# Building x plus beta in device memory with accumulating transfers

### Which function is being tuned?

```python
# x: (100000, 128) f32, 25000 edges; src, dst: int32; dst is sorted
h = relu(layernorm(x))
x1 = x + L0(h)          # first graph layer, with a layer norm of its own at the end
out = x1 + L1(relu(layernorm(x1)))

def L0(h):
    m = relu(concat(h[src], h[dst], edge_attr) @ msg_W1 + msg_b1) @ msg_W2 + msg_b2
    agg = segment_sum(m, dst, 100000)
    u = relu(concat(h, agg) @ upd_W1 + upd_b1) @ upd_W2 + upd_b2
    t = h + u
    that = (t - mean(t)) * rsqrt(var(t) + eps)
    return that * ln_gamma + ln_beta
```

### What does the change do?

A table xb of 100000 x 128 floats in device memory takes the place of VectorE's addition. For each turn of eight steps SyncE first writes beta to 4096 rows of it (2 MB) from a wide copy of beta; GpSimd then issues, on its own queue, one transfer that adds the same 4096 rows of x to them; and SyncE loads the sums group by group into n_xb. The addition at line 955 is removed, and with it the wait of the x loads on that addition.

```diff
@@ -29,6 +29,8 @@
 P = 128
 TILES = 4
 GROUP = TILES * P
+WIDE = 16
+CHUNK = 8 * GROUP
 LN_EPS = 1e-5
 NO_ROW = 1 << 20
 
@@ -95,6 +97,7 @@
     NG = -(-n_nodes // GROUP)
     EG = src_cols.shape[0]
     n_edges = EG * GROUP
+    N_CHUNKS = -(-n_nodes // CHUNK)
     assert D == P and NG > 12 and EG >= 8
 
     x1_table = nc.dram_tensor("x1_scratch", [n_nodes + n_edges, D], F32, kind="Internal").ap()
@@ -107,6 +110,7 @@
     rcount_d = nc.dram_tensor("rcount_scratch", [EG, GROUP], F32, kind="Internal").ap()
     counts_d = nc.dram_tensor("counts_scratch", [2, EG, GROUP], BF16, kind="Internal").ap()
     rowidx_d = nc.dram_tensor("rowidx_scratch", [EG, P, TILES], I32, kind="Internal").ap()
+    xb_d = nc.dram_tensor("xb_scratch", [n_nodes, D], F32, kind="Internal").ap()
     carry_d = nc.dram_tensor("carry_scratch", [3, EG + 1], F32, kind="Internal").ap()
 
     ctx = ExitStack()
@@ -129,6 +133,7 @@
 
         free_b = sb("free_b", [P, 3, P])
         gamma_b, beta_b, b2b_b = (free_b[:, k, :] for k in range(3))
+        beta_wide = sb("beta_wide", [P, WIDE, P])
         msg_W1s = sb("msg_W1s", [P, 3, P])
         msg_W2s = sb("msg_W2s", [P, 1, P])
         upd_W1s = sb("upd_W1s", [P, 2, P])
@@ -227,13 +232,15 @@
 
         L = sems("lists", "idx idx_out count ends_out ends_in carry carry_out carry_in rcount rcount_out")
         W = sems("folded", "pe dve rows_in")
-        N = sems("n", "stats link var sd norms xn hT_ps hT u_ps uT d_ps t that scaled xb x1 "
+        N = sems("n", "stats link var sd norms xn hT_ps hT u_ps uT d_ps t that scaled x1 "
                       "x1n h1T_ps h1T v0_ps v1_ps v0T v1T o_ps out")
         n_x_in, n_x1_stored, n_out_stored = slot_sems("n_x_in", 4), slot_sems("n_x1_stored", 8), slot_sems("n_out_stored", 2)
         A = sems("a", "stats t_stats link var sd norms xsn xdn s_ps d_ps sT dT m_ps mT sum u_ps uT o_ps xb t that scaled new")
         a_idx_in, a_xs_in, a_xd_in, a_attr_in = (slot_sems(f"a_{w}_in", 2) for w in ("idx", "xs", "xd", "attr"))
         a_same_in, a_stored = slot_sems("a_same_in", 1), slot_sems("a_stored", 1)
         a_counts_in = sem("a_counts_in")
+        beta_in, beta_stored, x_added = map(sem, ("beta_in", "beta_stored", "x_added"))
+        n_xb_in = slot_sems("n_xb_in", 4)
         map_own_in = sem("map_own_in")
         map_set_in, map_set, map_get_in, map_got, map_stored = (
             slot_sems(f"map_{w}", 2) for w in ("set_in", "set", "get_in", "got", "stored"))
@@ -290,6 +297,19 @@
 
             rows = t[n_nodes - GROUP:n_nodes, :] if last_group(g) else t[bass.ds(g.index * GROUP, GROUP), :]
             return rows.rearrange("(p j) f -> p (j f)", p=P)
+
+        def chunk_of(i):
+
+            return At(i.turn + 1, 0, 1)
+
+        def last_chunk(c):
+            return isinstance(c.turn, int) and (c.index + 1) * CHUNK > n_nodes
+
+        def chunk_rows(t, c):
+
+            rows = t[c.index * CHUNK:n_nodes, :] if last_chunk(c) else t[bass.ds(c.index * CHUNK, CHUNK), :]
+            wide = 2 if last_chunk(c) else WIDE
+            return rows.rearrange("(a b) f -> a (b f)", b=wide)
 
         def edge_rows(t, g):
 
@@ -365,9 +385,33 @@
                 g = i + 3
                 if g.inside(NG):
                     if (g + -4).inside(NG):
-                        sp.wait_ge(N["xb"], (g + -4).done)
                         sp.wait_ge(N["xn"], (g + -4).done)
                     sp.dma_start(n_x[g.ring(4)][:, :], node_rows(x, g)).then_inc(n_x_in[g.ring(4)], 16)
+                c = chunk_of(i)
+                if i.slot == 0 and c.inside(N_CHUNKS):
+                    if isinstance(c.turn, int) and c.index == 0:
+                        sp.wait_ge(beta_in, 16)
+                    else:
+                        sp.wait_ge(beta_stored, (c + -1).uses(1, 16))
+                    rows = chunk_rows(xb_d, c)
+                    if last_chunk(c):
+                        sp.dma_start(rows.rearrange("(p a) f -> p a f", p=16),
+                                     beta_wide[0:16, 0:2, :].rearrange("p b f -> p (b f)").unsqueeze(1)
+                                     .broadcast_to([16, rows.shape[0] // 16, 2 * P])).then_inc(beta_stored, 16)
+                    else:
+                        sp.dma_start(rows.rearrange("(p a) f -> p a f", p=P),
+                                     beta_wide[:, :, :].rearrange("p b f -> p (b f)").unsqueeze(1)
+                                     .broadcast_to([P, CHUNK // (WIDE * P), WIDE * P])).then_inc(beta_stored, 16)
+                g = i + 1
+                if g.inside(NG):
+                    if (g + -4).inside(NG):
+                        sp.wait_ge(N["x1"], (g + -4).done)
+                    of = At(g.turn, 0, 1)
+                    if last_group(g):
+                        sp.wait_ge(x_added, 16 * N_CHUNKS)
+                    elif g.slot == 0:
+                        sp.wait_ge(x_added, of.uses(1, 16))
+                    sp.dma_start(n_xb[g.ring(4)][:, :], node_rows(xb_d, g)).then_inc(n_xb_in[g.ring(4)], 16)
                 if isinstance(i.turn, int):
                     list_stores(i.index)
                 q, e = i.quarter()
@@ -675,6 +719,8 @@
 
             act.dma_start(free_b[:, :, :], free_rows.rearrange("(o k) f -> o k f", o=1).broadcast_to([P, 3, P])
                           ).then_inc(weights_in, 16)
+            act.dma_start(beta_wide[:, :, :], free_rows[1:2, :].unsqueeze(1).broadcast_to([1, WIDE, P]).broadcast_to([P, WIDE, P])
+                          ).then_inc(beta_in, 16)
             for dst, src in ((upd_W1s, upd_W1), (upd_W2s, upd_W2), (W2as, W2a), (W2bs, W2b),
                              (msg_W1s, msg_W1), (msg_W2s, msg_W2), (W1as, W1a), (W1bs, W1b)):
                 act.dma_start(dst[:, :, :], src.rearrange("(k p) n -> p k n", p=P)).then_inc(weights_in, 16)
@@ -948,12 +994,6 @@
                     if eb.inside(EG):
                         dve.wait_ge(A["stats"], eb.done)
                     variances(edge_norms, eb.ring(2), A["link"], eb.done).then_inc(A["var"], 1)
-                g = i
-                if g.inside(NG):
-                    if (g + -4).inside(NG):
-                        dve.wait_ge(N["x1"], (g + -4).done)
-                    dve.tensor_tensor(tiles(n_xb[g.ring(4)]), tiles(n_x[g.ring(4)]), beta_b.unsqueeze(1).broadcast_to([P, TILES, P]),
-                                      ALU.add).then_inc(N["xb"], 1)
                 if isinstance(i.turn, int):
                     edge_counts(i.index)
 
@@ -1067,6 +1107,12 @@
 
             def step(i):
                 q, e = i.quarter()
+                c = chunk_of(i)
+                if i.slot == 3 and c.inside(N_CHUNKS):
+                    pool.wait_ge(beta_stored, c.uses(1, 16))
+                    if not isinstance(c.turn, int) or c.index:
+                        pool.wait_ge(x_added, (c + -1).uses(1, 16))
+                    pool.dma_start(chunk_rows(xb_d, c), chunk_rows(x, c), accum_op=ALU.add, max_dma_last_dim=8192).then_inc(x_added, 16)
                 g = i + -2
                 if g.inside(NG):
                     s = g.ring(2)
@@ -1076,7 +1122,7 @@
                     if (g + -8).inside(NG):
                         pool.wait_ge(N["out"], (g + -8).done)
                         pool.wait_ge(n_x1_stored[g.ring(8)], ring_landed(g + -8, 8))
-                    pool.wait_ge(N["xb"], g.done)
+                    pool.wait_ge(n_xb_in[g.ring(4)], ring_landed(g, 4))
                     pool.tensor_tensor(n_x1[g.ring(8)][:, :], n_scaled[s][:, :], n_xb[g.ring(4)][:, :], ALU.add
                                        ).then_inc(N["x1"], 1)
```

### What does the profiler show before the change?

How to read it: one execution, slowest core, us unless ns; L and a number is a source line. 1 busy time by engine, 2 the same in 40 slices (tenths; PEclk the granted TensorE clock), 3 DMA queues, 4 the chain that set the end, 5 groups by cost and what they waited for, 6 DMA issues and landing times.

```text
span 2650.7 us, 46570 instructions
## 1 busy us (share of the span) xinstructions
PE 2391.2 (90%) x11377; PEld 1459.2 (55%) x11377; DVE 2229.2 (84%) x7877; ACT 1639.4 (62%) x3585; POOL 1980.4 (75%) x1772
## 2 busy tenths in 40 slices
PE   2699999999999999999999999999968998988897
PEld 1355655566556556655656566556544554554454
DVE  3899999999999999999999999999946555555553
ACT  1477777777777777777777777777743333333332
POOL 2778888888888886877877887788657676776674
PEclk8799999999999999999999999999989999999999
DMA  9343333433334333333333333333334344444341
GB/s 75 82 119 119 118 121 105 127 111 120 111 116 121 117 117 117 121 116 119 117 121 105 126 112 120 114 115 120 108 92 124 113 121 114 116 121 114 111 117 55
DMA packets 294976, 298.81 MB, mean 113 GB/s; under 512 B 122695, under 2 KB 175445, under 8 KB 294924
## 3 DMA queue, kind: packets, MB, share of 16 engines
q1 hardware_dynamic: 254972, 246.57, 32.1%
q0 software_dynamic: 37632, 50.10, 6.8%
q10 hardware_dynamic: 2320, 1.57, 0.2%
HBM read 170.07 MB, written 129.55 MB: 113 GB/s over the span
## 4 chain that ended last, share of the span: by engine, by line
DVE 58%; PE 22%; issue 12%; another core or an unknown queue 3%; ACT 2%; DMA 1%; POOL 1%; DVEq 1%; SPq 0%; POOLq 0%; ACTq 0%
DVE nn_stats L797 16%; PE bank L509 15%; DVE room L823 10%; DVE room L955 7%; PE bank L520 4%; DVE room L900 4%; DVE en_stats L797 4%; DVE room L893 3%; DVE room L910 2%; DVE nn_sumsq L811 2%; PE bank L503 2%; DVE nn_mean L808 2%; DVE nn_both L804 1%; DVE nn_rstd L815 1%
## 5 line engine op out<-in xcount | busy, mean ns | idle before, releaser
L672 ACT ACTIVATE room<-room,nn_shift,nn_rstd 128x128 f32<-128x128 f32 x1568 | 623.5, 486 | 28.1 <-DVE nn_shift L817 27.9
L1054 POOL TENSOR_TENSOR room<-room,free_b 128x512 f32<-128x512 f32 x343 | 440.2, 1284 | 234.5 <-ACT room L672 147.6
L509 PE MATMUL bank<-room,W2as 128*128 128x512 f32 x1176 | 545.8, 593 | 1.2 <-DVE room L1012 1.2
L520 PE MATMUL bank<-W2bs,room 128*128 128x128 f32 x3920 | 505.2, 283 | 13.9 <-issue 12.4
L520 PEld LDWEIGHTS bank<-W2bs,room 128*128 128x128 f32 x3920 | 463.1, 194 | 60.8 <-issue 60.7
L797 DVE BATCH_NORM_STATS2 nn_stats<-room 128x6 f32<-128x128 f32 x2352 | 471.5, 273 | 4.8 <-POOL room L1080 4.7
L659 ACT ACTIVATE room<-bank,cols 128x512 f32<-128x512 f32 x392 | 263.7, 685 | 281.9 <-PE bank L509 178.6
L658 ACT ACTIVATE room<-bank 128x512 f32<-128x512 f32 x588 | 335.0, 593 | 162.9 <-PE bank L503 112.6
L659 ACT ACTIVATE room<-bank,b2a_full 128x512 f32<-128x512 f32 x490 | 316.1, 685 | 185.8 <-PE bank L509 122.5
L503 PE MATMUL bank<-ident,room 128*128 128x128 f32 x2352 | 344.7, 277 | 72.2 <-issue 37.8
L503 PEld LDWEIGHTS bank<-ident,room 128*128 128x128 f32 x2352 | 286.0, 143 | 212.9 <-issue 172.3
(11 more groups left out here) (90 smaller groups left out, 3404.3 us busy)
## 6 DMA issues: line engine op xcount, KB each, us to landing
x_scratch<-room SPq DMA_DIRECT2D x245, 256.0 KB
room<-x SPq DMA_DIRECT2D x196, 256.0 KB
out<-room SPq DMA_DIRECT2D x196, 256.0 KB
room<-edge_attr_T SPq DMA_DIRECT2D x98, 256.0 KB
room<-same_scratch SPq DMA_DIRECT2D x98, 256.0 KB
room<-x_scratch SPq DMA_DIRECT2D x49, 256.0 KB
room<-rcount_scratch SPq DMA_DIRECT2D x49, 256.0 KB
room<-x,srcidx POOLq DMA_INDIRECT x196
```

What stands on the lines that cost most here:

```text
L509: last = pe.matmul(ps[:, :], weights[:, row, h * P:(h + 1) * P], part[:, :], start=(k == 0), stop=(k == len(parts) - 1))
L520: last = pe.matmul(tile(ps, j), tile(part, j), weights[:, h, :], start=(bias is None and h == 0), stop=(last_of and (bias is None or j == ...
L672: last = act.activation(tile(dst, j), tile(src, j), ACT.Identity, bias=norms.shift[r][:, c:c + 1], scale=norms.rstd[r][:, c:c + 1])
L1054: return pool.tensor_tensor(tiles(dst), tiles(src), row.unsqueeze(1).broadcast_to([P, TILES, P]), op)
```

### What were the times without the change?

| what | value |
|---|---|
| time, median of 3 runs (lowest to highest) | 2557.41 us (2557.36 to 2557.96) |
| the profiled execution: span | 2650.7 us |
| busy: PE, VectorE, GpSimd, ScalarE | 2391.2, 2229.2, 1980.4, 1639.4 us |
| DMA, mean rate over the span | 113 GB/s |
| the chain that ended last: VectorE, PE, issue | 58%, 22%, 12% |

### What was predicted before the run?

The prediction took VectorE to set the first phase's pace, with PE the next limit. About 60 us gained from the addition less 12 us lost at the start gave -48 us: 2510 us, range 2465 to 2585.

### What happened to the run time?

Change in run time: +6.2%.

The changed kernel takes 2714.45 us (2711.88 to 2722.70, 4 runs) against 2557.68 us before: slower by 157 us, ratio 1.0616 with a 95% interval of 1.0596 to 1.0636.

The account below looks back on a forecast made before the run.

Parts of the forecast that it names:

- the overlap: DMA queues, each turn: the added fill, accumulation and loads run beside the other work, an accumulation taking 15 to 25 us.
- VectorE's addition is worth about 60 us: Steps of the first phase: removing VectorE's 1.097 us addition brings back about 0.3 us per step, at most 0.44, over 196 steps.
- the forecast 8.4 us a step: First phase: VectorE's need per step without the addition, where a step took 9.52 us and PE needed 9.08 us.
- PE's mean idle share (4.6%): First phase: PE, 95.4% busy, needs 9.08 of 9.52 us per step, so at most 0.44 us can come back.
- The added traffic fits, because the mean DMA share is about 0.8 at worst: DMA engines, each turn: 10.5 MB more raises their share from 0.38 to about 0.8 at worst, which still fits.
- 0.38 and 36 of 76 us: DMA engines: share of 0.38 before the change, and some 36 us of each 76 us turn for the added 10.5 MB.
- The danger on the other side is the gathers behind the accumulation on GpSimd's queue, at 50 us per accumulation: GpSimd's queue: slow accumulations delay endpoint gathers, 25 turns lose about 17 us, time near 2930 us; slower had chance 0.24.
- 33 us of slack: GpSimd's queue: the some 33 us until VectorE needs the endpoint gathers issued behind an accumulation.
- The start loses 12 us: Kernel start: the first group waits for one fill and one accumulation, about 12 us lost.
- The accumulation is priced from the copy's rate, with its second read: DMA, each turn: reading 2.1 MB twice and writing it, priced at the hardware queue's 290 GB/s; one takes 15 to 25 us.

### Why was the prediction wrong?

The forecast was a gain of 48 us (2510 us); the kernel lost 157 us. The main cause is the accumulation in GpSimd's 25 transfers: with the same transfers as plain copies, by the profile's count the same bytes and packets, the kernel took 2585.6 us in place of 2714.5 us, so accumulating costs 129 us; without the transfers it took 2570.7 us. The step that failed is the overlap: the forecast took the added traffic to cost nothing because the DMA engines had room for it on average.

- *VectorE's addition is worth about 60 us.* The sign was right, the size was not. With the addition left out and nothing added, the kernel went from 2556.3 to 2526.3 us: 30 us, 0.17 us a step and not 0.3 (x had eight buffers in that run in place of four, whose share was not measured). VectorE did not fall to the forecast 8.4 us a step but to 8.7 us (93.8% of 9.30 us). PE's mean idle share (4.6%) was read as a reserve that the addition could release. In fact the eight steps of a turn differ: the first three of each four kept their lengths to within 0.1 us, but for one that grew by 0.6 us, and only the fourth shrank, from 10.0 to 9.1 us. PE was at 96.6% afterwards. That PE's matmuls are what holds the other steps was not tested by a run of its own.

- *The added traffic fits, because the mean DMA share is about 0.8 at worst.* (The forecast's own terms, 0.38 and 36 of 76 us, make 0.85.) The share was 0.68, and the added traffic took some 26 us of a turn (0.68 of 81.3 us less 0.38 of 76.5 us), less than the forecast 36 us; that it fits on average still did not make it free. This is the step that failed: an accumulation of 2 MB was sized as 15 to 25 us (14.8 us measured from issue to landing), but what else needs the engines in those microseconds was not asked. During one, the DMA share stood at about 1.0 for 15 us, GpSimd's queue had 83.1% of the engines' time, and a 3 KB load (the running counts that the matmuls of an edge group need) that took 1.57 us elsewhere took 10.63 us. PE waited 5.05 us for it and resumed at a granted clock of 0.50; such a wait came once per turn of eight steps, 52.3 us of PE in 1000 us, against 0.9 us with plain copies. SyncE issues this load right behind the accumulation, because its new wait for GpSimd's sum holds it back until then. That the load went on another queue than the accumulation did not save it. The Trainium skill, "DMA: Bandwidth & Descriptors", section "Queues, rings and completion order", says that each DMA engine goes round between the queues that have work and drains a whole packet of one before it turns to the next; the 83.1 to 17.3% split does not contradict that, but no run here shows the order of the packets.

- *The danger on the other side is the gathers behind the accumulation on GpSimd's queue, at 50 us per accumulation.* The direction was named and the victim was wrong. The forecast gave the gathers 33 us of slack, an accumulation landed 14.8 us after its issue and not 50, and between 600 and 1600 us no engine waited for a gather. The victims were transfers on the other queue with little slack or a ring of two buffers: first the counts (5.05 us late after 10.63 us, so some 5.6 us of slack in that turn), and with the counts loaded ahead of the accumulation (48 us gained, 2666.9 us) the store of a result, which took 11.97 us and held one of two result buffers. Mending single waits therefore does not mend the cause: with the counts moved and the start shortened as well, the kernel still took 2638.0 us.

- *The start loses 12 us.* It lost 48.6 us (first result at 173.6 in place of 125.0 us). The missed term is the 30.61 us load of the wide copy of beta, which SyncE waits for before its first index load; making the copy on the chip brought the first result to 145.4 us and the time down by 22 us. Most of the rest comes from the first accumulations: with them left out, and the wide load as it was, the first result came at 157.9 us.

- *The accumulation is priced from the copy's rate, with its second read.* The bytes gave the right order of size (6.3 MB at 290 GB/s are 22 us; 14.8 us from issue to landing were measured), but the run with plain copies was needed to see the difference: 11.4 us of each engine against 6.2 us. The Trainium skill, "Collectives: The Full Stack", section "Stop ④ — SDMA + CCE: where bytes move and the add happens", describes the add that the DMA engines do in a collective as "read-read-write with the add free in between". Here, outside a collective, the transfer with the add occupied the engines 1.8 times as long as the copy; whether the second read or the add itself takes the time was not tried.

The times by themselves make a ladder: from 2526.3 us with the addition left out, the fills, loads and the later start add 44 us (2570.7 us), the copies 15 us (2585.6 us) and accumulating 129 us (2714.5 us). The first phase agrees with it: from the changed kernel to the one without transfers the steady part falls from 1949.2 to 1819.6 us and the start by 15.7 us, 145 us together, against 143.7 us measured.

### What carries over to other kernels?

A mean DMA share says whether bytes fit, not whether a small transfer comes in time: before adding a burst, list the transfers with the least slack (issued shortly before use, or holding a ring of two) and hold the burst's length against that slack, on every queue and not only its own. An accumulating transfer should be priced by a run of its own, beside a copy of the same rows. And what an engine's work is worth should be read step by step within the loop: an idle share of PE averaged over steps of different length is not a reserve that another engine's saving releases.

### What did the runs show of the hardware that was not expected?

- Two transfers with the same 44304 packets and 101.30 MB on GpSimd's queue differ in engine time by the accumulation alone: 11.4 against 6.2 us per engine for 2 MB.
- A load that repeats one 512-byte row 2048 times took 30.61 us, one that repeats it 128 times and is issued first on its queue 3.76 us.
- A stall of PE of 5 us was followed by a lower clock: the granted clock of the next 3 us was 0.50, and the matmuls of line 587, half of which come right behind such stalls, took 863 ns on average, against 645 ns in the kernel with plain copies.
